# One eighth of the copies of transposed P moves from ScalarE to VectorE, in a fused attention and FFN kernel on 8 cores

**Profiler page.** How to read it: one execution, slowest core, us unless ns; L and a number is a source line. 1 busy time by engine, 2 the same in 40 slices (tenths; PEclk the granted TensorE clock), 3 DMA queues, 4 the chain that set the end, 5 groups by cost and what they waited for, 6 DMA issues and landing times.

```text
span 3634.8 us, 54598 instructions; the slowest of 8 cores (3601.0 to 3634.8 us)
## 1 busy us (share of the span) xinstructions
PE 3422.6 (94%) x18280; PEld 1777.2 (49%) x18280; DVE 2464.3 (68%) x5447; ACT 1226.9 (34%) x1832; POOL 119.4 (3%) x104
## 2 busy tenths in 40 slices
PE   6999989999999899878999999999999999999996
PEld 2776655555555555434444444444444444444442
DVE  1443469889888777435766666667677787766666
ACT  1111139999999776533200000000001111100113
POOL 0000000000000111110000000000000000000000
PEclk9999989999999999988999999999999999999998
DMA  9623211111112845568311111132222222211114
GB/s 167 112 50 73 53 29 19 22 25 28 25 34 38 135 97 105 111 164 278 129 39 41 38 38 39 38 98 71 61 84 96 85 84 85 85 50 40 59 38 165
DMA packets 157183, 275.37 MB, mean 76 GB/s; under 512 B 69616, under 2 KB 79984, under 8 KB 147056
## 3 DMA queue, kind: packets, MB, share of 16 engines
q1 hardware_dynamic: 149040, 234.14, 23.6%
q0 software_dynamic: 7872, 37.75, 6.8%
HBM read 238.16 MB, written 71.43 MB: 85 GB/s over the span
## 4 chain that ended last, share of the span: by engine, by line
PE 81%; DMA 7%; issue 4%; DVE 4%; ACT 2%; SPq 1%; DVEq 0%; POOL 0%; ACTq 0%; POOLq 0%
PE ps L533 33%; PE ps L548 16%; PE ps L382 6%; PE ps L470 5%; PE ps L413 5%; PE ps L437 5%; DMA rd<-rr 3%; PE ps L371 3%; PE ps L377 3%; PE ps L453 2%; PE ps L499 1%; DVE Sbig L781 1%; DMA On<-ond 1%; ACT PTs L615 1%; DMA wk<-wk_in 1%
## 5 line engine op out<-in xcount | busy, mean ns | idle before, releaser
L533 PE MATMUL ps<-x2T,dec 128*128 128x512 bf16 x5632 | 1217.6, 379 | 11.4 <-DVE dec L875 8.6
L533 PEld LDWEIGHTS ps<-x2T,dec 128*128 128x128 bf16 x5632 | 551.2, 98 | 677.0 <-issue 14.1
L548 PE MATMUL ps<-dec,hT 128*128 128x512 bf16 x2656 | 576.8, 379 | 8.6 <-DVE hT L960 3.2
L781 DVE TENSOR_SCALAR_CACHE_REDUCE Sbig<-ps 128x1024 f32<-128x1024 f32 (+3 forms) x464 | 503.5, 1106 | 59.8 <-PE ps L413 24.5
L588 ACT ACTIVATE Pbig<-Sbig,mneg 128x2048 bf16<-128x2048 f32 (+7 forms) x256 | 428.6, 1675 | 43.9 <-DVE mneg L805 40.1
L689 ACT ACTIVATE sil<-ps 128x512 f32<-128x512 f32 x176 | 95.8, 595 | 966.5 <-PE ps L533 950.4
L548 PEld LDWEIGHTS ps<-dec,hT 128*128 128x128 bf16 x2656 | 259.2, 98 | 326.2 <-issue 18.1
L413 PE MATMUL ps<-K,Qt 128*128 128x512 bf16 (+2 forms) x1264 | 378.9, 366 | 32.4 <-DVE Sbig L781 20.0
L470 PE MATMUL ps<-PTs,V 128*128 128x512 bf16 (+1 forms) x1208 | 372.8, 389 | 32.7 <-ACT Oraw L605 17.7
L863 DVE TENSOR_SCALAR dec<-X 128x512 uint16<-128x512 uint16 x792 | 183.5, 288 | 263.3 <-PE ps L548 173.8
L875 DVE TENSOR_TENSOR dec<-dec,X 128x2048 bf16<-128x2048 f16 x264 | 323.4, 1225 | 28.6 <-DVE dec L873 1.4
(11 more groups left out here) (99 smaller groups left out, 2606.4 us busy)
## 6 DMA issues: line engine op xcount, KB each, us to landing
X<-units_in SPq DMA_DIRECT2D x264, 256.0 KB, 2.6
Rsb<-rd SPq DMA_DIRECT2D x64, 256.0 KB, 5.3
xs<-x_in POOLq DMA_DIRECT2D x7, 2048.0 KB, 19.6
x2d<-r SPq DMA_DIRECT2D x12, 1024.0 KB, 5.8
wq<-wq_in POOLq DMA_DIRECT2D x4, 2048.0 KB, 83.6
qd<-Qst SPq DMA_DIRECT2D x64, 128.0 KB, 1.9
Qt<-qd SPq DMA_DIRECT2D x16, 512.0 KB, 7.4
ond<-Ost SPq DMA_DIRECT2D x16, 512.0 KB, 6.9
```

The lines of the kernel that those rows point to most:

```text
L533: ins = te.matmul(bank(4 * (m % 2) + 2 * up + half), wt[:, n, 128 * b:128 * b + 128], x2T[:, 4 * n + b, 512 * half:512 * half + 512], star ...
L548: ins = te.matmul(bank(tt), hT[:, 11 * n + b, 128 * tt:128 * tt + 128], wt[:, n, :], start=(b == 0 and n == 0), stop=(b == 10 and n == 3))
L781: v.tensor_scalar(S_row(s)[:, 1024 * e:1024 * e + wid], sbuf2(n)[:, :wid], -SCALE, None, ALU.mult, ALU.min, accum_out=mm[:, s % 4, e:e + 1 ...
```

**Starting point.**

| | us |
|---|---|
| three timed executions | 3881.31, 3957.49, 3634.75 |
| profiled execution | 3636.68 |
| its span, slowest core (core 7) | 3634.8 |
| spans of the eight cores | 3601.0 to 3634.8 |
| TensorE matmuls busy | 3422.6 (94%) |
| VectorE busy | 2464.3 (68%) |
| ScalarE busy | 1226.9 (34%) |

**Reference program.**

```python
# x: (4, 4096, 2048) f32; 16 query heads, 4 key/value heads of 128
q = x @ Wq.T;  k = x @ Wk.T;  v = x @ Wv.T        # RoPE on q and k
scores = einsum('bhqd,bhkd->bhqk', q, k) * DH ** -0.5
scores = where(iq >= ik - 128, scores, -inf)      # causal, 128 keys ahead seen
attn = softmax(scores)
out = einsum('bhqk,bhkd->bhqd', attn, v) @ Wo.T
x = layernorm(x + out)
gate, up = x @ dequant_fp4(gate_up).T             # 2 x 5632 columns
y = (silu(gate) * up) @ dequant_fp4(down).T
y = y / rms(y)
x = layernorm(x + y)
```

**Modification.** The choice of the copying engine by the pair's number changes: VectorE copied pairs 3 and 7 of each eight, and copies pairs 1, 4 and 6 of each eight after. ScalarE has the others. The counts of events that the waits use follow from the same function; nothing else changes.

```diff
 def on_dve(g):
-    return g % 4 == 3
+    return g % 8 in (1, 4, 6)
```

**Effect.** Change in run time: +0.55%.

The kernel after the change takes 1.0055 times the kernel before, 95% interval 1.0037 to 1.0073: about 20 us slower. Its lowest runs were 3648.28, 3648.66 and 3654.85 us, beside 3629.74, 3634.75 and 3636.69 us before. Of the other runs, here and in the experiments, nothing is read, since a part of the chip ran at a lower clock in them.

A forecast was written before the change was run, and what follows sets the result against it. In attention's long rows ScalarE, TensorE and VectorE were all taken as close to full, with ScalarE and VectorE changing places; shorter TensorE waits against a later row minimum summed to -5 us, from 3,635 to 3,630 us, range 3,595 to 3,672.

The forecast's parts named there:

- The copies stay in attention, 76 of them, at 0.587 and 0.685 us each: Attention stage, about 1,050 of 3,635 us: an eighth of 604 copies moves; ScalarE loses 44 us, VectorE gains 52 us.
- The two engines just change places: the fullest one is at 94% as before: Long rows, 700 to 1,100 us: 33 copies move, ScalarE falls to about 354 us, VectorE rises to about 378 of 400.
- losses by one wait only, ScalarE's for the row minimum: Long rows: VectorE may deliver the row minimum later, making ScalarE wait; bounded by a few us per 400.
- TensorE's waits for ScalarE would shrink, for a gain of about 5 us: Long rows: ScalarE reaches the output copy sooner, winning part of TensorE's waits, a few us per 400; net sum -5 us.
- Nothing would change after 1,100 us: Attention after 1,100 us: both copying engines have slack (161 and 165 of 200 us busy), TensorE leads, so no change.
- The rival, that VectorE's load would stretch the long rows by 26 us: Roughly 550 us of long rows: VectorE sets row time, adding half of 52 us, to about 3,660 us; no separate chance given.

**Why the prediction was wrong.**

The kernel was forecast to gain 5 us and lost about 20 (1.0055 times the kernel before, interval 1.0037 to 1.0073). The times after, 3648 to 3655 us, lie inside the range that was given, but the way was wrong.

The main cause of the measured outcome is a changed order on ScalarE, not the load that was moved. A long row has four pairs of key blocks, and its exponential runs in two pieces. The second piece is placed behind two copies of ScalarE's own. With the new choice of pairs, these are the second and fourth pair in every other long row, so the piece waits for the fourth transposes; these wait for the fourth score chunk, this for VectorE's second eviction, and VectorE's next row waits for the piece. Only moving the piece ahead of the row's third pair, with all of VectorE's work as in the change, brought the first four tiles (27 to 32 key blocks, 16 rows each) from 376.7 to 354.6 us (360.5 before the change) and the kernel to 0.9967 of the kernel before. Putting the piece behind the fourth pair in every other row, with VectorE at its old share of one copy in four, gave 376.7 us from 352.6.

- **The copies stay in attention, 76 of them, at 0.587 and 0.685 us each: right.** 75 moved, at medians of 0.585 and 0.685 us.
- **"The two engines just change places: the fullest one is at 94% as before": this is the step that failed.** It took busy times as if a copy were free to run at any point of its engine's stream, and allowed for losses by one wait only, ScalarE's for the row minimum, at a few us. Nothing was asked of what the changed pair numbers do to the rule that places the exponential. From 700 to 1,100 us of core 7 VectorE was forecast at 378 us and was busy 362, TensorE at 373 and was busy 366, ScalarE at 354 and was busy 350: the rows took longer, and the engines waited for one another. The wait for the row minimum hardly moved (14.2 to 15.1 us). ScalarE's wait for transposes went from 9.3 to 32.4 us, TensorE's for score evictions from 8.4 to 19.0 and VectorE's for exponentials from 9.1 to 17.4. In the sum itself two roundings are off by a little: VectorE's comes to 377 us, and the fullest engine was at 93% before.
- **TensorE's waits for ScalarE would shrink, for a gain of about 5 us: the wait shrank, the gain did not come.** The wait for the copy of the output bank went from 12.6 to 2.4 us between 540 and 1,100 us on core 1. But in the same stretch ScalarE's wait for transposes grew from 11.5 to 48.4 us, TensorE's for score evictions from 9.5 to 27.5 and VectorE's for exponentials from 10.8 to 26.6.
- **Nothing would change after 1,100 us: roughly right.** On core 1 the kernel after was 17.9 us behind at the end of the seventh tile (1,098 us before) and 19.2 us at the end of the thirteenth. On the eight cores it was 14 to 21 us behind at the first point and 8 to 25 at the second, where the scatter of the shorter tiles is in it.
- **The rival, that VectorE's load would stretch the long rows by 26 us: wrong as the cause, though near in size.** The load cost 7.7 us in the first four tiles, by two kernels with the piece ahead of the third pair, one with a quarter of the copies on VectorE and one with three eighths. They also place the copies at other pairs, so the 7.7 us hold both. With the piece behind the third and fourth pairs in turn, the same two shares took 376.7 us each, so there the load cost nothing.

The Trainium skill, "PSUM — Partial Sum Buffer", section "Engine vs sequencer instructions", says that the queues of ScalarE and VectorE are strict FIFO and that matmuls start and complete in program order. The trace agrees: in the kernel after, a second piece started at 721.50 us though it had its inputs since 716.75, and ScalarE idled 1.68 us of that time for the copy ahead of it.

Without the late piece the change is not slow: with the piece ahead of the third pair, the same share and pairs took 0.9967 of the kernel before. That does not bear out the reason that was given for a gain, since the place of VectorE's copy in the row changed as well.

Left open: of the 20 us of the whole kernel, 16.2 lie in the first four tiles and 3.1 in tiles 4 to 8 (25 to 17 blocks), where moving the piece alone brought 352.7 us to 344.2. The shorter tiles scatter by up to 11 us a tile from core to core in both kernels, and what the slowest core's time owes to them was not split off.

**What to carry to other kernels.**

When a copy moves from one engine to another, write down each engine's stream for one row before and after, and look for rules that count an engine's own instructions: moving a copy also moves everything that is placed by such a count. For each instruction that frees a buffer, follow what it stands behind, through the other engines' streams, and see if that chain comes back to the buffer's next user. The busy shares of this kernel (ScalarE 373, TensorE 373 and VectorE 355 of 400 us) showed none of this: they do not tell where in a stream a copy lands.

**What was not expected.**

The place of one 0.69 us copy per row, at the same share, was worth more than an eighth of all the copies. With VectorE's copy at the second pair and not between the last eviction and the row minimum, the first four tiles took 352.6 us, not 360.5, although the exponential's second piece fell behind the third pair with it. With the piece ahead of the third pair as well they took 346.9 us. In the tiles of 32 and 31 blocks, where the kernel before also had the piece ahead of the third pair in all rows but one, the place of the copy alone thus gave 13.3 us (194.7 to 181.4), and the larger share cost 6.2 (187.6). The placement of the piece alone spans 30 us at one share and one choice of pairs (346.9 to 376.7).
